# Score and count of a linear-attention layer moved from the query into the eps term of the head norm

**Profile.** One profiled execution on the slowest core, in us unless ns is written; L12 is line 12 of the kernel. 1 busy time (PEld: TensorE's weight loads), 2 busy tenths in 40 slices (PEclk: granted clock), 3 DMA queues, 4 the chain that ended last, 5 costly groups with the idle time before them and its releaser, 6 DMA issues.

```text
span 81.8 us, 1429 instructions; the slowest of 8 cores (80.3 to 81.8 us)
## 1 busy us (share of the span) xinstructions
PE 72.9 (89%) x508; PEld 53.2 (65%) x508; DVE 57.4 (70%) x144; ACT 43.5 (53%) x99; POOL 34.9 (43%) x57
## 2 busy tenths in 40 slices
PE   3977999999999999999999989995999989996660
PEld 3976896494485545635645446883998979975520
DVE  1165899699999976999999997056264365978130
ACT  6024578395669797654278403846125285491710
POOL 2001012298498179999999598800000000500400
PEclk9999999999888999999999999999999999999999
DMA  1958999999972000000000000000000000000001
GB/s 16 262 136 280 297 324 302 320 340 321 346 279 78 0 4 0 0 0 0 0 0 0 0 0 4 8 0 0 0 0 0 0 0 8 0 0 0 0 0 64
DMA packets 3463, 6.93 MB, mean 85 GB/s; under 512 B 512, under 2 KB 1664, under 8 KB 3328
## 3 DMA queue, kind: packets, MB, share of 16 engines
q1 hardware_dynamic: 3456, 6.84, 27.0%
HBM read 6.71 MB, written 0.13 MB: 84 GB/s over the span
## 4 chain that ended last, share of the span: by engine, by line
PE 51%; DVE 27%; ACT 9%; issue 5%; DMA 4%; DVEq 0%; ACTq 0%
DVE xc L969 10%; PE PS L379 7%; PE PS L545 5%; PE PS L358 4%; PE PS L551 4%; PE PS L566 4%; DVE past_src L1021 4%; PE PS L367 4%; DMA x_all<-in_packed 4%; PE PS L348 3%; PE PS L479 3%; PE PS L310 2%; PE PS L320 2%; PE PS L529 2%; PE PS L489 2%
## 5 line engine op out<-in xcount | busy, mean ns | idle before, releaser
L969 DVE SCALAR_TENSOR_TENSOR xc<-PS,small,xc 128x446 f32<-128x446 f32 (+2 forms) x30 | 19.1, 672 | 1.7 <-ACT xc L608 1.3
L348 PE MATMUL PS<-before_own 128*128 128x128 f32 x96 | 14.8, 303 | 1.4 <-DVE before_own L917 1.3
L348 PEld LDWEIGHTS PS<-before_own 128*128 128x128 f32 x96 | 13.7, 216 | 2.1 <-DVE before_own L917 1.3
L379 PE MATMUL PS<-hT,w_x 128*128 128x448 f32 x32 | 14.1, 570 | 0.0
L662 ACT ACTIVATE xc<-xc 128x448 f32<-128x448 f32 x10 | 5.5, 576 | 5.9 <-DVE xc L969 5.9
L379 PEld LDWEIGHTS PS<-hT,w_x 128*128 128x128 f32 x32 | 5.8, 197 | 4.2 <-issue 3.7
L905 POOL TENSOR_TENSOR q_parts<-q_act,small 128x256 f32<-128x256 f32 x1 | 0.6, 618 | 16.7 <-ACT q_act L776 16.7
L608 ACT ACTIVATE xc<-PS,small 128x448 f32<-128x448 f32 x10 | 6.3, 626 | 1.7 <-PE PS L379 1.4
L872 POOL TENSOR_TENSOR src<-xsd,ex_slot 128x512 f32<-128x512 f32 x6 | 6.3, 1077 | 0.0
L809 POOL COPY hT_own<-hT 128x64 f32<-128x64 f32 x4 | 0.9, 236 | 12.0 <-ACT hT L621 12.0
L468 PEld LDWEIGHTS PS<-ident_sb,xc 128*128 128x128 f32 (+1 forms) x32 | 3.5, 134 | 3.2 <-issue 2.7
(11 more groups left out here) (179 smaller groups left out, 142.6 us busy)
## 6 DMA issues: line engine op xcount, KB each, us to landing
x_all<-in_packed SPq DMA_DIRECT2D x4, 256.0 KB, 5.2
experts_w<-in_packed SPq DMA_DIRECT2D x1, 1024.0 KB, 12.2
w_x<-in_packed SPq DMA_DIRECT2D x1, 512.0 KB, 7.1
w_z<-in_packed SPq DMA_DIRECT2D x1, 512.0 KB, 7.5
w_out_sb<-in_packed SPq DMA_DIRECT2D x1, 512.0 KB, 10.4
w_qk<-in_packed SPq DMA_DIRECT2D x1, 512.0 KB, 11.3
cb_m<-in_packed SPq DMA_DIRECT2D x1, 448.0 KB, 8.6
rows<-in_packed SPq DMA_DIRECT2D x1, 288.0 KB, 8.0
```

Of the source, the lines that this page charges most:

```text
L348: pe.matmul(PS[:, bank, 0:P], before_own[:, :], before_own[:, :], start=True, stop=True)
L379: mm = pe.matmul(unit_psum(n), w_x[:, M_AT[m], kd, :], hT[:, kd, 2 * pair:2 * pair + 2, 0:PAST], start=(kd == 0), stop=(kd == KD - 1))
L969: dve.scalar_tensor_tensor(mine[:, :, tap:], unit_psum(n)[:, :, 0:PAST - tap], conv_w[:, m, HALO - tap:TAPS - tap], mine[:, :, tap:], ALU. ...
```

**Old kernel.**

| | before |
|---|---|
| median of 3 runs | 83.48 us (83.15 to 83.51) |
| profiled execution, its own time | 83.56 us |
| its span on the slowest core (core 6) | 81.8 us (the 8 cores: 80.3 to 81.8) |
| busy share of the span: TensorE, VectorE, ScalarE, GpSimd | 89%, 70%, 53%, 43% |
| third sublayer from its normalisation (L1094) on | 65.60 us to the end |

**Computes.**

```python
q, k, v, g = silu(x @ Wq), x @ Wk, x @ Wv, x @ Wg        # 16 heads: q, k of 8, v of 16
q, k = rotary(q), rotary(k)
logits = einsum('bhld,hdr->bhlr', v, router_w)            # two routes
scores = softmax(logits)
onehot = one_hot(argmax(scores))
norm   = 1 / cumsum(onehot, axis=2)                       # count of earlier tokens of the same route
q_exp  = q * (scores * onehot) * norm
k_exp  = k * onehot
qk = einsum('bhld,bhmd->bhlm', q_exp, k_exp) * 8 ** -0.5  # causal
o  = einsum('bhlm,bhmd->bhld', qk * tril, v)
o  = (o - mean(o)) / sqrt(var(o) + 1e-5)                  # over the 16 of a head
out = (silu(g) * o) @ Wout
```

**Change tried.** The query is no longer scaled by score and count, so that o comes out larger by the factor count / score (and by constants). The norm takes this out again if its eps is scaled by the square of that factor: `eps_over` holds (count / (1 + |tanh|)) squared times constants, and two matmuls add it over the heads into the banks in which the variance is then summed. The reciprocal is now that of 1 + |tanh|, in two halves of 64 columns: one where the reciprocal of the count stood, one after the products. ScalarE adds 1 in a pass of its own, and squares the count and the reciprocal; GpSimd multiplies the two squares. The gate is projected ahead of v; TensorE no longer waits for v before the head sums, and one filler goes. VectorE waits for the first copy of v ahead of the first product with v and for all four ahead of the second. v is scaled by a constant in its copy, and Ln has no bias any more.

```diff
+VALUE_SCALE = 8 ** -0.5 / 8
...
+        cnt_sq, eps_over = z[:, 0:P], z[:, P:2 * P]
...
             project3(PS[:, K_BANK, 0:2 * DK], lambda kd, n: w_qk[:, kd, (2 + n) * P:(3 + n) * P], 2)
+            project3(PS[:, 0, 0:DV], lambda kd, n: w_g[:, kd, n * P:(n + 1) * P], KD)
             project3(PS[:, 7, 0:DV], lambda kd, n: w_v[:, kd, n * P:(n + 1) * P], KD)
-            project3(PS[:, 0, 0:DV], lambda kd, n: w_g[:, kd, n * P:(n + 1) * P], KD)
-
-            pe.wait_ge(v_sb, B)
-            keep_warm(WARM_VALUES[0])
+
+            pe.wait_ge(th_ready, 1)
+            pe.wait_ge(x2_ready, 1)
...
             keep_warm(WARM_VALUES[1], X2_BANK)
+            pe.wait_ge(eps_over_ready, 1)
+            pe.wait_ge(g_sb, 1)
+            for vd in range(KD):
+                pe.matmul(PS[:, VAR_BANKS[vd], 0:P], heads_m[:, vd, :], eps_over[:, :], start=True, stop=False)
             for kd in range(KD):
                 pe.wait_ge(sq3_ready, kd + 1)
-                pe.matmul(PS[:, VAR_BANKS[kd], 0:P], heads_m[:, KD, :], o_sq[:, kd, :], start=True, stop=True)\
+                pe.matmul(PS[:, VAR_BANKS[kd], 0:P], heads_m[:, KD, :], o_sq[:, kd, :], start=False, stop=True)\
...
-            act.activation(th[:, :], th[:, :], ACT.Abs, scale=0.5 * float(QK) ** -0.5).then_inc(th_ready, 1)
+            act.activation(th[:, :], th[:, :], ACT.Abs).then_inc(th_ready, 1)
+            act.wait_ge(th_ready, 2)
+            act.activation(th[:, :], th[:, :], ACT.Identity, bias=one_col[:, :]).then_inc(th_ready, 1)
...
+            act.wait_ge(route, 2 + B)
+            act.activation(cnt_sq[:, :], cnt[:, :], ACT.Square, scale=2.0 * VALUE_SCALE * float(QV * EPS) ** 0.5).then_inc(cnt_sq_ready, 1)
             act.wait_ge(pr_ps, 4)
+            act.activation(g[:, :, :], PS[:, 0, 0:DV].rearrange("p (k t) -> p k t", k=KD), ACT.Silu).then_inc(g_sb, 1)
+            act.wait_ge(pr_ps, 5)
             for lag in range(B):
                 at, n = PAIR_AT[lag] * OWN, (B - lag) * OWN
-                act.activation(v[:, :, at:at + n], PS[:, 7, 0:DV].rearrange("p (k t) -> p k t", k=KD)[:, :, 0:n], ACT.Copy)\
+                act.activation(v[:, :, at:at + n], PS[:, 7, 0:DV].rearrange("p (k t) -> p k t", k=KD)[:, :, 0:n], ACT.Copy,
+                               scale=VALUE_SCALE)\
                    .then_inc(v_sb, 1)
-            act.wait_ge(pr_ps, 5)
-            act.activation(g[:, :, :], PS[:, 0, 0:DV].rearrange("p (k t) -> p k t", k=KD), ACT.Silu).then_inc(g_sb, 1)
+            act.wait_ge(inv_ready, 2)
+            act.activation(inv_score[:, :], inv_score[:, :], ACT.Square).then_inc(inv_ready, 1)
             act.preload_act_table_set("natural_log_exp_and_others")
...
-                act.activation(dev[:, kd, :], PS[:, VAR_BANKS[kd], 0:P], ACT.Ln, scale=1.0 / QV, bias=eps_col[:, :])\
+                act.activation(dev[:, kd, :], PS[:, VAR_BANKS[kd], 0:P], ACT.Ln, scale=1.0 / QV)\
...
             pool.tensor_tensor(by_batch(q[:, :]), q_parts[:, 0, :, :], q_parts[:, 1, :, :], ALU.add).then_inc(q_rotated, 1)
+            pool.wait_ge(cnt_sq_ready, 1)
+            pool.wait_ge(inv_ready, 3)
+            pool.tensor_tensor(eps_over[:, :], cnt_sq[:, :], inv_score[:, :], ALU.mult).then_inc(eps_over_ready, 1)
...
-            dve.wait_ge(route, 2 + B)
-            dve.reciprocal(cnt[:, OWN:], cnt[:, OWN:]).then_inc(route, 1)
+            dve.wait_ge(th_ready, 3)
+            dve.reciprocal(inv_score[:, 0:P // 2], th[:, 0:P // 2]).then_inc(inv_ready, 1)
...
-            dve.wait_ge(th_ready, 2)
-            dve.wait_ge(route, 3 + B)
-            dve.scalar_tensor_tensor(score[:, :], th[:, :], 0.5 * float(QK) ** -0.5, cnt[:, :], ALU.add, ALU.mult)\
-               .then_inc(route, 1)
...
             dve.wait_ge(q_rotated, 2)
-            dve.wait_ge(route, 4 + B)
-            dve.tensor_tensor(q[:, :], q[:, :], score[:, :], ALU.mult).then_inc(rotated, 1)
-            dve.wait_ge(rotated, 4)
             dve.tensor_tensor(pairs(prod, 0), by_batch(q[:, :]), by_batch(k[:, :]), ALU.mult).then_inc(prod_ready, 1)
+            dve.wait_ge(rotated, 3)
...
-            dve.wait_ge(v_sb, B)
+            dve.reciprocal(inv_score[:, P // 2:], th[:, P // 2:]).then_inc(inv_ready, 1)
             for part, cols in enumerate((slice(0, P), slice(P, NPAIR * OWN))):
+                dve.wait_ge(v_sb, B if part else 1)
                 dve.wait_ge(weights_ps, part + 1)
```

More of the change, by code:

```diff
@@ L167, in decoder_layer @@
         acc3, xc3 = sb("acc3", KD, B, OWN), sb("xc3", KD, P)
-        th, ind, eq, cnt, score = sb("th", P), sb("ind", P), sb("eq", NPAIR, OWN), sb("cnt", P), sb("score", P)
+        th, ind, eq, cnt, inv_score = sb("th", P), sb("ind", P), sb("eq", NPAIR, OWN), sb("cnt", P), \
+            sb("inv_score", P)
+        cnt_sq, eps_over = z[:, 0:P], z[:, P:2 * P]
         q_act, q_parts, k_parts = sb("q_act", 2, P), sb("q_parts", 2, B, OWN), sb("k_parts", 2, B, OWN)
@@ L173, in decoder_layer @@
         og = sb("og", KD, P)
+        cnt_sq_ready, eps_over_ready, inv_ready = sem("cnt_sq_ready"), sem("eps_over_ready"), sem("inv_ready")
         in_x = [sem(f"in_x{b}") for b in range(B)]
@@ L779, in _ @@
             act.activation(x2[:, :], PS[:, X2_BANK, 0:D], ACT.Copy).then_inc(x2_ready, 1)
+            act.wait_ge(route, 2 + B)
+            act.activation(cnt_sq[:, :], cnt[:, :], ACT.Square, scale=2.0 * VALUE_SCALE * float(QV * EPS) ** 0.5).then_inc(cnt_sq_ready, 1)
             act.wait_ge(pr_ps, 4)
+            act.activation(g[:, :, :], PS[:, 0, 0:DV].rearrange("p (k t) -> p k t", k=KD), ACT.Silu).then_inc(g_sb, 1)
+            act.wait_ge(pr_ps, 5)
             for lag in range(B):
                 at, n = PAIR_AT[lag] * OWN, (B - lag) * OWN
-                act.activation(v[:, :, at:at + n], PS[:, 7, 0:DV].rearrange("p (k t) -> p k t", k=KD)[:, :, 0:n], ACT.Copy)\
+                act.activation(v[:, :, at:at + n], PS[:, 7, 0:DV].rearrange("p (k t) -> p k t", k=KD)[:, :, 0:n], ACT.Copy,
+                               scale=VALUE_SCALE)\
                    .then_inc(v_sb, 1)
-            act.wait_ge(pr_ps, 5)
-            act.activation(g[:, :, :], PS[:, 0, 0:DV].rearrange("p (k t) -> p k t", k=KD), ACT.Silu).then_inc(g_sb, 1)
+            act.wait_ge(inv_ready, 2)
+            act.activation(inv_score[:, :], inv_score[:, :], ACT.Square).then_inc(inv_ready, 1)
             act.preload_act_table_set("natural_log_exp_and_others")
-            act.wait_ge(pool_const, 2)
             for kd in range(KD):
```

**Forecast.** The prediction took TensorE and the hand-over of v as the bound ahead of the head sums; freeing TensorE of the wait and filler gains 0.55 us, nearly all kept: 83.48 - 0.55 = 82.93 us, range 82.55 to 83.40 us.

**Outcome.** Change in run time: -0.95%.

| | before | after |
|---|---|---|
| median of 9 runs | 83.48 us (83.15 to 83.82) | 82.70 us (82.39 to 83.21) |
| ratio to the kernel before | | 0.9905, 95% interval 0.9877 to 0.9933 |
| span on the slowest core (core 6 both times) | 81.8 us | 80.9 us |
| from the transposes of the normalised input to VectorE's last addition | 12.82 us | 12.18 us |

The kernel is faster by 0.95%, 0.79 us by the ratio. The last line of the table measures the stage that the change touches, on the slowest core: it begins with the two transposes (66.20 us before, 66.14 us after) and ends where VectorE starts the addition that the store waits for (79.02 and 78.32 us). It is 0.64 us shorter. On all eight cores it takes 12.82 to 12.83 us before and 12.16 to 12.18 us after, so the trace places 0.64 to 0.67 us of the gain here; the rest of the 0.79 us lies within the interval of the ratio (0.56 to 1.03 us).

The account below looks back on a forecast made before the run.

Parts of the forecast that it names:

- TensorE's wait for v and the filler set the start of the head sums: Ahead of the head sums on TensorE: without both, they start near 72.15 us instead of 72.71 us, 0.55 us gained.
- the product as a second condition: Head sums start when projections and first product are both done; after the change the product is done by 71.8 us.
- that the wait and the filler each cost time as they stand on the chain: On TensorE ahead of the head sums: waiting for v's copies (0.90 us), then the filler (0.49 us), delays the start.
- the product starts near 71.5 us: On VectorE: the first product starts about 71.5 us instead of 72.28 us, as some 0.8 us of work goes.
- the bound that the forecast used: On TensorE after the change: the projections end later than the product, so the head sums start near 72.15 us.
- from the product with v to the store nothing changes: Behind the head sums: no change up to the store, so nearly all of the 0.55 us is kept.
- what was added has room: Ahead of the variance matmuls: TensorE idles 1.14 us, and the two eps matmuls cost 0.98 us in all.
- The way to a slower kernel that the forecast named: Eps operand as late as 75.5 us, variance matmul at 76.5 us, not 76.07 us: 83.9 us; chance of slower 0.09.

Follow-up runs that it names:

- TensorE's part alone: Kernel before with the gate projected ahead of v, without TensorE's wait for v and filler; score and count still scale q: ratio 1.0003, stage 12.90 us.

**Why the forecast held as a sum, and which steps of it were wrong.**

The forecast was 82.93 us, 0.55 us less than before, in a range of 82.55 to 83.40 us; 82.70 us were measured, 0.79 us less by the ratio of 0.9905 (0.9877 to 0.9933). The direction and the range held, but the gain was put down to the wrong cause, and one term was missing.

**Main cause.** The head sums of q*k start 0.47 us sooner (6.51 to 6.04 us behind the transposes that open the stage) because VectorE finishes the first product of q and k 0.48 us sooner (6.37 to 5.89 us): the two products with the score are gone from its queue and the reciprocal ahead of it went from 0.75 to 0.55 us. Taking TensorE's wait for v and its filler out of the kernel before, with the gate ahead of v but score and count still on the query, left the head sums at 6.52 us and gave a ratio of 1.0003 (0.9976 to 1.0030), with TensorE idle for 0.59 us until the product came. Making the whole change except that TensorE kept its wait for v, its filler and the order of v and gate brought the head sums to 6.34 us and the ratio to 0.9955 (0.9928 to 0.9981), and from there removing the filler alone brought them to 6.04 us, ratio 0.9897 (0.9862 to 0.9932). So the earlier product is worth 0.17 us by itself; the other 0.30 us it brings only once wait and filler no longer stand in series.

**Wrong step: TensorE's wait for v and the filler set the start of the head sums.** The forecast put the gain down to these two leaving TensorE, because the chain of the kernel before runs through the copies of v (0.90 us) and the filler (0.49 us). The chain names one releaser. The product was done at 72.57 us and the head sums started at 72.71 us, a distance of 0.14 us; the changed kernel shows 0.15 us between the same two events. So in the kernel before the product set the start; wait plus filler would have allowed it 0.17 us sooner, at the 6.34 us that were measured with the product out of the way. The forecast did list the product as a second condition, but compared it only after the change, not before.

**Wrong with it: that the wait and the filler each cost time as they stand on the chain.** Put back alone into the changed kernel, the filler cost nothing: the stage took 12.17 us against 12.18 us. The wait for v without the filler cost nothing either (head sums at 6.04 us). Only the two in series come out later than the new product, by 0.30 us at the start of the head sums and by 0.22 us at the end of the stage (12.34 us with the filler, 12.12 us without). Taking out either of them would have done, and the new order of gate and v is not needed for the gain.

**Step mis-sized: the product starts near 71.5 us.** It started at 71.75 us on the slowest core: of the 0.8 us that VectorE was to save, 0.47 us came, counted from the transposes. The query was there at 71.48 us, as forecast, but VectorE was still at the three products of k with the route mask that stand ahead, which took 0.69 us instead of 0.50 us. From the timeline of VectorE of the kernel before:

```profile
...
70.88 0.43 DVE L1145 SCALAR_TENSOR_TENSOR score<-th,cnt 128x128 f32<-128x128 f32 x1
...
71.54 0.50 DVE L1151 TENSOR_TENSOR k_same<-k,eq 128x96 f32<-128x96 f32 x3
71.96 0.28 DVE L1155 TENSOR_TENSOR q<-q,score 128x128 f32<-128x128 f32 x1
...
```

The longest of the three took 0.46 us instead of 0.26 us while GpSimd was adding up q (71.02 to 71.48 us). In the kernel before, where the score's work is still on VectorE, the three start after that addition (70.70 to 71.16 us). There it is the product that forms the score that runs beside it, and it took 0.43 us; the forecast counted it, like the other product with the score (0.28 us), at 0.29 us. The Trainium skill, page SBUF — State Buffer, section Terms, says that VectorE and GpSimd arbitrate for a shared pair of ports and the loser is blocked for the other's whole instruction. The rows agree as far as a longer product beside the addition goes (0.20 us longer, with 0.34 us of overlap), but no run isolates it. The head sums came at 72.18 us all the same (72.15 us forecast). That was luck: the bound that the forecast used, the end of the projections (72.07 us), happened to lie beside the one that held.

**Wrong step: from the product with v to the store nothing changes.** The eps no longer comes as a bias operand of the two Ln, and each takes 0.09 us less (0.37 to 0.28 us, 0.35 to 0.26 us); both lie in series on ScalarE, so the path is 0.18 us shorter. With a column of zeros as bias, the same path took 0.99 us again instead of 0.81 us. This term was in the diff, as `bias=eps_col` taken away, and the forecast left it out. That kernel, which also has one more wait ahead of the squares of o, had a ratio of 0.9965 (0.9944 to 0.9986) and a stage of 12.41 us instead of 12.18 us.

**Right: what was added has room.** The two eps matmuls took 0.61 us, less than the 0.98 us forecast, and TensorE idled 0.70 us more before the squares came. The way to a slower kernel that the forecast named, a late eps operand, did not occur: its chain of reciprocal, square and product on GpSimd was done at 73.85 us, far ahead of the 75.5 us that were feared.

So 0.47 us at the head sums and 0.18 us at the Ln make up the 0.64 us of the stage. The remaining 0.15 us of the measured gain lie outside the stage that the change touches and within the interval of the ratio; no cause is claimed for them.

**What to carry to other kernels.**

Before you count a wait on the chain as a gain, look at when the other inputs of the same instruction arrive: here the product came 0.14 us ahead of the start, the length of a bare hand-over, and was the real bound, so removing the wait and the filler alone gave nothing. In a diff that moves a constant elsewhere, price also the operand that falls away: a bias column on two ScalarE operations in series was worth 0.18 us, over a quarter of the stage's gain. And price a filler by putting it back alone: here the same one cost nothing where TensorE would have waited for the product, and 0.30 us at the head sums where it stood behind the wait for v.

**What the runs showed of the hardware beyond that.**

In these kernels a semaphore wait that had long been met was not free where it stood directly ahead of an instruction on the chain. Put back ahead of ScalarE's squares, with its condition met since the start of the kernel, it made the step from the sum to the square 0.06 us longer (0.02 us became 0.02 + 0.02 + 0.04 us in the chain). The changed kernel has dropped one such wait there and gained one ahead of the second product with v, where the two products start 0.65 us apart instead of 0.58 us. The two cancel, so from the head sums to the squares both kernels take the same: 3.00 us before and 3.01 us after. With neither wait (the changed kernel with v ahead of the gate, TensorE's wait for v and no filler) it was 2.95 us. With both it was 3.07 us, in the changed kernel with the bias column and the wait at the squares put back, and in the kernel before with TensorE's part alone changed, where VectorE's wait for all copies of v moved with it.

The fp32 reciprocal of VectorE was steep in its width: 0.75 us for 96 columns and 0.55 us for 64, an estimate of some 6 ns for each column more, where a product of two tiles goes from 0.18 us at 32 columns to 0.28 us at 128, some 1 ns. Two halves of 64 columns (0.55 and 0.54 us) cost more than the one of 96, but only the first lay ahead of the product.
